# Adding the bias of a ternary layer to the residual by accumulating DMA transfers instead of GpSimd adds

## What was changed

`add_bias` no longer computes. It issues one DMA transfer from GpSimd that reads the bias from HBM, repeated over 128 partitions and two tiles, and adds it to the pair of residual tiles on its way into SBUF (512 KB per pair, sixteen pairs). VectorE waits for the completion of the transfer, on one of four semaphores used in turn. The slots in which `add_bias` stands are the same. The other edited tables (`OWN_HEADWISE`, `OWN_LOW`) list the same members in another order.

```diff
-        ln_var, rstd_ready, ln_ready, ln_applied, ln_lowered, biased = (sem(n) for n in (
-            "ln_var", "rstd_ready", "ln_ready", "ln_applied", "ln_lowered", "biased"))
+        ln_var, rstd_ready, ln_ready, ln_applied, ln_lowered = (sem(n) for n in (
+            "ln_var", "rstd_ready", "ln_ready", "ln_applied", "ln_lowered"))
+        biased = [sem(f"biased{i}") for i in range(4)]
...
             def add_bias(j, pair, b):
+                n = BIASED[j, pair, b]
                 pool.wait_ge(ln_lowered if (j, pair) in ROWS_BY_DVE else ln_applied, APPLIED[j, pair, b] + 1)
                 if rows_by_pool(j, pair, b):
                     pool.wait_ge(rows_ready, POOL_ROWS[j, pair, b] + 1)
-                if b == 0:
-                    pool.wait_ge(bias_in, 16)
-                for t in (pair, pair + 1):
-                    ins = pool.tensor_tensor(xs(b)[:, t, :], xs(b)[:, t, :], k["bf0"][:, :], ALU.add)
-                ins.then_inc(biased, 1)
+                bias = inputs["bf0"].rearrange("(u d) -> u d", u=1).partition_broadcast(P).broadcast_to([P, 2, D])
+                pool.dma_start(xs(b)[:, pair:pair + 2, :], bias, accum_op=ALU.add).then_inc(biased[n % 4], 16)
...
                 elif (stage, what) == ("X", "f"):
-                    dve.wait_ge(biased, BIASED[1, n - n % 2, b] + 1)
+                    e = BIASED[1, n - n % 2, b]
+                    dve.wait_ge(biased[e % 4], 16 * (e // 4 + 1))
                     add_to(use, cscale[:, n:n + 1])
                     residual_stats(2, use)
```

More of the change, by code:

```diff
@@ L177 @@
 EACH = {"store": 5, "load k1": 0, "load v1": 2, "load x": 5, "load k0": 7, "load v0": 12}
-OWN_HEADWISE = {0: {("X", 0), ("X", 6), ("Y", 6), ("X", 2), ("Y", 1), ("X", 4), ("Y", 4), ("X", 7), ("Y", 3)},
[3 rows of a table removed]
-OWN_LOW = {0: {("Y", 0), ("X", 6), ("X", 5), ("X", 1), ("Y", 1), ("X", 7)},
-           1: {("Y", 0), ("Y", 2), ("X", 5), ("X", 1), ("Y", 1), ("X", 7)},
-           6: {("Y", 0), ("X", 6), ("X", 5), ("X", 1), ("Y", 1), ("X", 7)}, 7: {("Y", 0), ("X", 1), ("Y", 1), ("X", 7), ("Y", 3)}}
+OWN_HEADWISE = {0: {("X", 0), ("X", 6), ("Y", 4), ("Y", 1), ("X", 2), ("Y", 3), ("X", 4), ("Y", 6), ("X", 7)},
[3 rows of a table added]
+OWN_LOW = {0: {("X", 6), ("X", 5), ("Y", 1), ("Y", 0), ("X", 1), ("X", 7)},
+           1: {("X", 5), ("Y", 1), ("Y", 0), ("X", 1), ("X", 7), ("Y", 2)},
+           6: {("X", 6), ("X", 5), ("Y", 1), ("Y", 0), ("X", 1), ("X", 7)}, 7: {("Y", 1), ("Y", 0), ("X", 1), ("Y", 3), ("X", 7)}}
 OWN_ROWS = {0: {(2, 2), (3, 2), (2, 0), (3, 0)}, 1: {(2, 2), (3, 2), (2, 0), (3, 0)}, 6: {(0, 0), (2, 0), (3, 0), (2, 2), (3, 2)},
```

## The computation

```python
x = x + L0_xattn(layernorm(x), ctx_1024)      # 16 heads of 32
x = x + L0_ffn(layernorm(x))                  # the part that the change touches
x = x + L1_xattn(layernorm(x), ctx_1024)      # 16 heads of 64
x = x + L1_ffn(layernorm(x))                  # a matrix given in the frequency domain

def L0_ffn(x):
    w = unpacked_ternary * weight_scale
    act_scale = 127.0 / maximum(max(abs(x), axis=-1, keepdims=True), 1e-05)
    x_dq = clip(round(x * act_scale), -128.0, 127.0) / act_scale
    return einsum('bsi,oi->bso', x_dq, w) + bias
```

## The kernel as it stood

| | |
|---|---|
| median of 3 runs | 1023.64 us (1022.96 to 1023.77) |
| time of the profiled execution | 1021.88 us |
| its span | 1020.1 us |
| mean granted TensorE clock | 0.964 |
| busy: TensorE matmul, VectorE, ScalarE, GpSimd | 881.5, 820.4, 657.0, 490.9 us |
| DMA queue q1, all transfers issued from SyncE | 129.26 MB, 61.2% of 16 engines |

### One profiled run, no edit

How to read it: one execution, slowest core, us unless ns; L and a number is a source line. 1 busy time by engine, 2 the same in 40 slices (tenths; PEclk the granted TensorE clock), 3 DMA queues, 4 the chain that set the end, 5 groups by cost and what they waited for, 6 DMA issues and landing times.

```text
span 1020.1 us, 18749 instructions
## 1 busy us (share of the span) xinstructions
PE 881.5 (86%) x6641; PEld 479.5 (47%) x6684; DVE 820.4 (80%) x1454; ACT 657.0 (64%) x1872; POOL 490.9 (48%) x527
## 2 busy tenths in 40 slices
PE   0788797977769989998999899989989997899598
PEld 0447574434335544554455445544554454444343
DVE  7998879798898789788978897899879878846623
ACT  2537854675777688768876877697578746615610
POOL 3726664542454465546545654665456534613311
PEclk9999999988789999999999999999999999899989
DMA  9772578594657557656784777387756654712705
GB/s 288 147 195 43 112 154 144 158 220 105 120 108 143 95 113 138 163 102 121 135 185 75 139 131 188 70 149 133 171 97 134 101 135 83 141 22 56 134 1 165
DMA packets 353788, 130.45 MB, mean 128 GB/s; under 512 B 334367, under 2 KB 343520, under 8 KB 350879
## 3 DMA queue, kind: packets, MB, share of 16 engines
q1 hardware_dynamic: 353695, 129.26, 61.2%
HBM read 33.57 MB, written 15.96 MB: 49 GB/s over the span
## 4 chain that ended last, share of the span: by engine, by line
PE 55%; DVE 22%; ACT 7%; DMA 6%; issue 5%; POOL 4%; SPq 2%; another core or an unknown queue 0%; ACTq 0%; DVEq 0%; POOLq 0%
PE wb L325 16%; PE wb L327 15%; PE wb L326 15%; DMA xT<-xh 3%; PE wb L1728 3%; DVE parts L1225 2%; ACT pr L1144 2%; DMA prT<-ph 2%; DVE ph L1520 2%; POOL pr L986 1%; DVE xh L1440 1%; DVE qc L1447 1%; ACT xh L1169 1%; DVE mx L1500 1%; DVE sm L1512 1%
## 5 line engine op out<-in xcount | busy, mean ns | idle before, releaser
L986 POOL TENSOR_TENSOR pr<-pr,sm 128x616 f32<-128x616 f32 x128 | 180.4, 1409 | 297.8 <-DVE sm L1515 297.8
L1144 ACT ACTIVATE pr<-scores,bound,factor 128x77 f32<-128x77 f32 x608 | 242.8, 418 | 7.0
L325 PE MATMUL wb<-xT,wq_hl 128*128 128x512 f16 (+1 forms) x400 | 154.4, 386 | 21.3 <-DMA xT<-xh 13.3
L326 PE MATMUL wb<-xT,wq_hl 128*128 128x512 f16 (+1 forms) x400 | 154.1, 385 | 0.0
L327 PE MATMUL wb<-xT,wq_hl 128*128 128x512 f16 (+1 forms) x400 | 153.8, 384 | 0.0
L1144 ACT ACTIVATION_READ_ACCUMULATOR pr<-scores,bound,factor 128x1 f32 x608 | 125.9, 207 | 0.0
L325 PE MATMUL wb<-wo_hl,qc 128*128 128x512 f16 x276 | 105.4, 382 | 9.5 <-DVE qc L1447 4.5
L1157 ACT ACTIVATE ph<-pr 128x618 f16<-128x618 f32 x128 | 93.7, 732 | 30.5 <-POOL pr L986 16.3
L327 PE MATMUL wb<-wo_hl,qc 128*128 128x512 f16 x276 | 105.3, 382 | 0.0
L326 PE MATMUL wb<-wo_hl,qc 128*128 128x512 f16 x276 | 105.1, 381 | 0.0
L1456 DVE SCALAR_TENSOR_TENSOR xr<-wb,factor,xr 128x512 f32<-128x512 f32 x72 | 52.6, 738 | 44.0 <-remote 23.7
(11 more groups left out here) (237 smaller groups left out, 2282.6 us busy)
## 6 DMA issues: line engine op xcount, KB each, us to landing
xr<-in_x SPq DMA_DIRECT2D x6, 1024.0 KB, 5.9
out_x<-xr SPq DMA_DIRECT2D x5, 1024.0 KB, 4.5
xr<-in_wk SPq DMA_DIRECT2D x3, 1024.0 KB, 7.7
xr<-in_wq SPq DMA_DIRECT2D x3, 1024.0 KB, 8.3
xr<-in_wv SPq DMA_DIRECT2D x3, 1024.0 KB, 5.9
k1b<-scr_k SPq DMA_DIRECT2D x16, 154.0 KB, 3.2
scr_k<-k1b SPq DMA_DIRECT2D x7, 308.0 KB, 5.7
x<-in_x SPq DMA_DIRECT2D x2, 1024.0 KB, 6.8
```

The lines of the kernel that those rows point to most:

```text
L325: pe.matmul(out, lhs(0), rhs(0), start=start, stop=False, **kw)
L326: pe.matmul(out, lhs(0), rhs(1), start=False, stop=False, **kw)
L986: pool.tensor_tensor(v, v, s, ALU.mult).then_inc(probs_ready, 1)
L1144: ins = act.activation(pr[U % 3][:, h // 4, cols], sc[:, U % 2, h // 4, cols], ACT.Exp, bias=bound[:, U % 2, h:h + 1], scale=k["factor"][: ...
```

## Expected

The path that sets the end was taken as 55% TensorE, 22% VectorE, 6% DMA, 4% GpSimd. GpSimd gain, bias wait and contention summed as 1023.6 - 2.5 + 0.5 + 3.5 = 1025.1 us, range 1017 to 1036 us.

## Timing with the edit

The edit cost 1.4% of the run time.

The changed kernel takes 1039.11 us in the median of four runs (1028.39 to 1042.43); the kernel before took 1023.30 us in the runs beside it. The ratio is 1.0144, with a 95% interval of 1.0089 to 1.0199: slower by 15 to 16 us. Its four runs lie 14 us apart, those of before less than 3 us. The profiled execution took 1042.43 us, with a span of 1040.6 us.

A forecast was written before the change was run, and what follows sets the result against it.

The forecast's parts named there:

- slower as the likeliest outcome: Whole kernel: chance 0.44 for slower, 0.31 for faster, 0.25 for within 0.2%.
- the price of contention: Transposes feeding TensorE: each transfer delays one by 1 us in a quarter to half of cases; 2 to 5 us kept.
- The gain on GpSimd: GpSimd's softmax products no longer delayed by bias adds: 1 to 4 us gained, less an unpriced issue cost.
- The wait for the bias: VectorE waiting for bias transfers, estimated 4 to 8 us to landing: rarely, 0 to 3 us in all.

## Afterwards

### Why the prediction was wrong

Forecast was 1025.1 us, from 1017 to 1036 us, with slower as the likeliest outcome; it measured 1039.11 us. The direction held, the size did not.

- **Main cause.** The bias transfers hold up the DMA transposes that feed TensorE. Each bias transfer is under way for about 4 us; eight of the sixteen hold a transpose up by it, and where the chain that ends last hangs on that transpose, TensorE stands idle. With 14 such transfers into a tile that nobody reads, and no bias at all, the kernel took 1039.88 us against 1020.21 us without any transfer. It goes by their place: with only the bias of each batch's second pair of tiles by DMA the kernel lost 11.35 us against the runs beside it (1033.31 us against 1021.96 us); with only the first pair's it took 1023.30 us, a ratio of 1.0008 whose interval (0.9997 to 1.0020) holds 1.
- **The step that failed: the price of contention.** The prediction took 1 us for a held-up transpose, in a quarter to a half of the cases, and kept 2 to 5 us of it. The share was right, eight of sixteen. The 1 us was not: the transposes that were held up landed mostly 2.3 to 3.2 us later than in the kernel before, and two at the first transfer 7.9 and 6.1 us later, 37.5 us in all. Near 384 us transposes run at 600 to 800 packets in a microsecond, fall to 0 to 21 in the midst of the bias transfer, and return at its end; the wait of the product of probabilities and values was 4.5 us in place of 0.6 us there, and TensorE's lag grew by 5.5 us. The prediction's argument was that the shared engines were already 61% busy, as if the two kinds would share them; a transpose in fact waited out most of the bias transfer. The Trainium skill, "DMA: Bandwidth & Descriptors", section "Issuing engines are not separate DMA queues", says that transfers of all issuers run on the same 16 DMA engines and interleave with each other. The trace agrees with the shared engines; as to interleaving, it shows some 160 transpose packets in a microsecond beside the first bias transfer and hardly any beside the one near 384 us.
- **A term that was missing: the clock.** The prediction counted waits only. Half of the growth of the profiled span is TensorE's busy time, 10.0 us more for the same matmuls, with 99.8 us at 1.2 GHz in place of 73.0 us. That the stalls caused this is not shown: 23.5 of the 26.8 us more lie ahead of 354 us and behind 893 us, away from most of the held-up transposes. With a quarter of the columns by the same transfers, 1028.00 us, the busy time did not rise at all (880.0 us against 881.5 us), and the loss of about 6 us was waiting alone.
- **The gain on GpSimd** was forecast as 1 to 4 us less the cost of an issue. Without adds and without transfers the kernel gained 1.7 us, so this term was in its range, at its lower end. The issue, which the prediction left without a price, costs 1.27 us, half of the 2.5 us that the pair of adds took.
- **The wait for the bias** was forecast as 0 to 3 us, from a landing of 4 to 8 us. The median landing was 6.5 us, and one of sixteen, at 12.3 us, made VectorE wait for 3.8 us in the profiled run. The forecast held but for that transfer, and the 14 transfers that nobody waits for brought the whole loss without it; with the first pairs alone by DMA the same wait was 0.9 us.
- **Accumulation.** The prediction gave it no price. The same transfers as plain writes took 1029.22 us, 10 us less than the accumulating ones, though their packets are under way for about as long (3.7 us against 3.8 us). Their issue is 0.45 us shorter and their landing 0.7 us earlier. Why that is worth half of the loss is open. The four runs of the changed kernel lie 14 us apart; the fastest (1028.39 us) had the highest mean granted clock, 0.963, and the slowest (1042.43 us) the lowest, 0.952.

### What to carry to other kernels

Where DMA transposes feed TensorE, count another transfer as time in which they may stand still (2 to 3 us for a transpose here), and ask at each issue which transpose is due in the next 4 to 6 us and whether the chain hangs on it. The 61% of busy DMA time did not tell of that. Work moved from an engine that is busy for 48% of the span to transfer engines that the chain runs through gained little (1.7 us here) and cost nine times as much (15 us). If only some of the transfers fall on such places, keep the old way for those: with the first pairs alone the change cost nothing that could be measured.

### What was not expected of the hardware

- A copy from another queue can all but stop the DMA transposes: 0 to 21 transpose packets in a microsecond in the midst of a bias transfer from GpSimd, over 600 before and after it. It does not always: some 160 in a microsecond went beside the first such transfer, which then took 9.0 us from its first packet to its last in place of 3.8 us.
- The length of an accumulating transfer of 256 rows hardly depended on the size of the rows: 3.4 us from the first packet to the last with 512 bytes a row, 3.8 us with 2 KB. The Trainium skill, "DMA: Bandwidth & Descriptors", section "Rules for kernel authors", advises to coalesce small transfers, since below 64 KB one pays mostly overhead; here overhead ruled at 128 KB too.
- An accumulating issue holds GpSimd for 1.27 us and a plain one of the same bytes for 0.82 us. The accumulating transfer moves in 272 packets, the plain one in 144.
